# Two-layer sequence kernel: the long branch's second half per sequence, inside the If of its middle product

## The edit

In groups 4 to 7 the 512-column `high_product` goes. Each sequence has a test at which TensorE, for the long branch, runs its own 128-column product into the same place, then one section of layer 1 (`output` or `hidden`), then waits for the activations and runs the middle product; for the other branches it runs that section of layer 1 alone, whose first matmul raises the semaphore `hi_done` in the product's place. The section thus stands in both arms of the If. ScalarE runs four 128x128 activations in place of one 128x512 for all sequences of these groups, whatever their branch, and its order changes with TensorE's. `last_product` moves behind the next group's first `hidden`, and the registers of the next period are loaded between the two.

```diff
--- before.py
+++ after.py
@@ -390,6 +390,9 @@
                 else:
                     nc.tensor.matmul(flat(at_hi[n][:]), w_in[:, 3, :], flat(xT[:, n % 2]), start=True, stop=True).then_inc(hi_done, 1)
 
+            def load_tile_experts(g):
+                return load_values(pe, f"pe_ex{g % 2}_", expert_of, g * G, G, E - 1)[1]
+
             def load_branches(n):
                 return load_values(pe, f"pe_br{n % 3}_", branch, n * G, G, BR - 1)
 
@@ -400,6 +403,22 @@
                     with pe.If_eq(c[j], SR):
                         nc.tensor.matmul(at_lo[n][:, j, :], w_mid[:, 0, :], h_lo[:, n % 2, j, :], start=True, stop=False)
                         nc.tensor.matmul(at_lo[n][:, j, :], w_mid[:, 1, :], h_hi[:, n % 2, j, :], start=False, stop=True)
+
+            def high_and_middle_around(n, j, c, between):
+
+
+                at = at_lo[n][:, j, :]
+                done = 4 + G * (n - 4) + j
+                with pe.If_eq(c[j], SR):
+                    pe.wait_ge(hi_ready, done)
+                    nc.tensor.matmul(p_hi[:, j, :], w_in[:, 3, :], xT[:, n % 2, j, :], start=True, stop=True).then_inc(hi_done, 1)
+                    between(False)
+                    pe.wait_ge(lo_ready, n + 1)
+                    pe.wait_ge(hi_ready, done + 1)
+                    nc.tensor.matmul(at, w_mid[:, 0, :], h_lo[:, n % 2, j, :], start=True, stop=False)
+                    nc.tensor.matmul(at, w_mid[:, 1, :], h_hi[:, n % 2, j, :], start=False, stop=True)
+                with pe.Else():
+                    between(True)
 
             def last_product(n, br):
                 if n == 1:
@@ -429,7 +448,7 @@
                     mm = nc.tensor.transpose(p_t[:, j, :], n_tok[:, n % 2, j, :], ident[:])
                 mm.then_inc(x1T_done, 2)
 
-            def hidden(i, after_mid=False):
+            def hidden(i, after_mid=False, for_hi=False):
                 pe.wait_ge(w_hid_loaded[i % SLOTS], 16 * (i // SLOTS) + 16)
                 pe.wait_ge(x1T_copied, 1 if i < 2 else 2 * (i // G) + 2)
                 if i == 1:
@@ -441,9 +460,11 @@
                                           start=True, stop=True)
                     if k == 0 and after_mid:
                         mm.then_inc(mid_passed, 1)
+                    if k == 0 and for_hi:
+                        mm.then_inc(hi_done, 1)
                 mm.then_inc(hid_done, 1)
 
-            def output(i, e, after_mid=False):
+            def output(i, e, after_mid=False, for_hi=False):
                 out_at = p_last[:, 0, :] if i == N - 1 else p_out[i // 2 % 2][:, i % 2, :]
                 if i < G:
                     pe.wait_ge(wo_early_loaded[i], 16)
@@ -508,6 +531,8 @@
             transpose_x(4)
             mid_product(3, c3)
             hidden(4, after_mid=True)
+            next_ex = load_tile_experts(1)
+            next_branches = load_branches(4)
             last_product(3, br3)
             output(3, None)
             pe.wait_ge(xT_copied, 6)
@@ -515,37 +540,41 @@
             for g in range(1, NG):
                 n = g + LEAD
                 i = g * G
-                _, ex = load_values(pe, "pe_ex", expert_of, i, G, E - 1)
-                if n < NG:
-                    c, br = load_branches(n)
-                hidden(i + 1)
+                ex, (c, br) = next_ex, next_branches
                 if n < NG:
                     first_product(n)
-                output(i, ex[0])
-                if n < NG:
-                    high_product(n)
-                hidden(i + 2)
-                if n + 1 < NG:
-                    pe.wait_ge(x1T_copied, 2 * n - 2)
-                    transpose_x(n + 1)
-                output(i + 1, ex[1])
-                if n < NG:
-                    mid_product(n, c)
-                elif n == NG + 1:
-                    pe.wait_ge(x1T_copied, 2 * NG - 2)
-                    transpose_n(NG - 1)
-                hidden(i + 3, after_mid=n < NG)
-                if n < NG:
+                    hidden(i + 1)
+                    high_and_middle_around(n, 0, c, lambda alone: output(i, ex[0], for_hi=alone))
+                    high_and_middle_around(n, 1, c, lambda alone: hidden(i + 2, for_hi=alone))
+                    if n + 1 < NG:
+                        pe.wait_ge(x1T_copied, 2 * n - 2)
+                        transpose_x(n + 1)
+                    high_and_middle_around(n, 2, c, lambda alone: output(i + 1, ex[1], for_hi=alone))
                     if n + 1 < NG:
                         pe.wait_ge(xT_copied, 2 * n)
                     else:
                         pe.wait_ge(x1T_copied, 2 * n - 2)
                     transpose_n(n - 1)
-                output(i + 2, ex[2])
-                if n < NG:
+                    high_and_middle_around(n, 3, c, lambda alone: hidden(i + 3, for_hi=alone))
+                    output(i + 2, ex[2], after_mid=True)
+                    hidden(i + G)
+                    next_ex = load_tile_experts(g + 1)
+                    if n + 1 < NG:
+                        next_branches = load_branches(n + 1)
                     last_product(n, br)
-                if i + G < N:
-                    hidden(i + G)
+                else:
+                    hidden(i + 1)
+                    output(i, ex[0])
+                    hidden(i + 2)
+                    output(i + 1, ex[1])
+                    if n == NG + 1:
+                        pe.wait_ge(x1T_copied, 2 * NG - 2)
+                        transpose_n(NG - 1)
+                    hidden(i + 3)
+                    output(i + 2, ex[2])
+                    if i + G < N:
+                        hidden(i + G)
+                        next_ex = load_tile_experts(g + 1)
                 output(i + 3, ex[3])
 
         @block.scalar
@@ -572,6 +601,10 @@
             def gelu_hi(n):
                 act.wait_ge(hi_done, n + 1)
                 nc.scalar.activation(h_hi[:, n % 2], at_hi[n][:], ACT.Gelu, bias=cols0[:, SR_HI:SR_HI + 1]).then_inc(hi_ready, 1)
+
+            def gelu_hi_of(n, j):
+                act.wait_ge(hi_done, 4 + G * (n - 4) + j + 1)
+                nc.scalar.activation(h_hi[:, n % 2, j, :], p_hi[:, j, :], ACT.Gelu, bias=cols0[:, SR_HI:SR_HI + 1]).then_inc(hi_ready, 1)
 
             def gelu_fin(n):
                 _, br = load_values(act, "act_br", branch, n * G, G, BR - 1)
@@ -633,20 +666,25 @@
             for g in range(1, NG):
                 n = g + LEAD
                 i = g * G
-                gelu_hidden(i + 1, ex[1])
                 if n < NG:
                     gelu_lo(n)
-                    gelu_hi(n)
-                gelu_hidden(i + 2, ex[2])
-                if n + 1 < NG:
-                    copy_xT(n + 1)
-                if n < NG:
+                    gelu_hi_of(n, 0)
+                    gelu_hidden(i + 1, ex[1])
+                    gelu_hi_of(n, 1)
+                    if n + 1 < NG:
+                        copy_xT(n + 1)
+                    gelu_hi_of(n, 2)
+                    gelu_hidden(i + 2, ex[2])
+                    gelu_hi_of(n, 3)
+                    copy_x1T(n - 1)
                     gelu_fin(n)
-                elif n == NG + 1:
-                    copy_x1T(NG - 1)
-                gelu_hidden(i + 3, ex[3])
-                if n < NG:
-                    copy_x1T(n - 1)
+                    gelu_hidden(i + 3, ex[3])
+                else:
+                    gelu_hidden(i + 1, ex[1])
+                    gelu_hidden(i + 2, ex[2])
+                    if n == NG + 1:
+                        copy_x1T(NG - 1)
+                    gelu_hidden(i + 3, ex[3])
                 if i + G < N:
                     _, ex = load_values(act, "act_ex", expert_of, i + G, G, E - 1)
                     gelu_hidden(i + G, ex[0])
```

## The program it belongs to

```python
# layer 0, branch picked per sequence
out_nr  = gelu(x @ w1_nr + b1_nr) @ w2_nr + b2_nr            # condition 0
out_tsr = gelu(x @ w1_tsr + b1_tsr) @ w2_tsr + b2_tsr        # condition 1
h = gelu(x @ w1_sr + b1_sr)                                  # condition 2: 128 -> 256
h = gelu(h @ w2_sr + b2_sr)                                  #              256 -> 128
out_sr = h @ w3_sr + b3_sr
x = layernorm(x + select(condition, out_nr, out_tsr, out_sr)) * gamma + beta
# layer 1, expert picked per sequence
h = gelu(x @ Wi[expert_idx] + bi[expert_idx])                # 128 -> 512
r = h @ Wo[expert_idx] + bo[expert_idx] + x                  # 512 -> 128
out = layernorm(r) * gamma[expert_idx] + beta[expert_idx]
```

## Baseline

| | before |
|---|---|
| median of three runs, us | 107.76 |
| range, us | 105.67 to 107.9 |
| time of the profiled execution, us | 106.12 |
| its span in the profile, us | 103.9 |
| TensorE busy in the span | 95.4 us, 92% |
| ScalarE busy | 66.2 us, 64% |
| VectorE busy | 68.2 us, 66% |
| GpSimd busy | 65.1 us, 63% |
| chain that ended last, TensorE's share | 78% |
| granted TensorE clock | 0.999 |

### Its profile

The page is one execution under the profiler, slowest core; times in us unless marked ns, Lnnn a source line. Parts: engine busy times, 40 slices in busy tenths (PEclk is TensorE's granted clock), DMA queues, the critical chain, the costliest instruction groups (busy, mean ns, idle before and its releaser), DMA issues.

```text
span 103.9 us, 3202 instructions
## 1 busy us (share of the span) xinstructions
PE 95.4 (92%) x770; PEld 88.7 (85%) x770; DVE 68.2 (66%) x273; ACT 66.2 (64%) x194; POOL 65.1 (63%) x135
## 2 busy tenths in 40 slices
PE   4889968999999999999999999999999999999920
PEld 4668738999689989998999899997999999999910
DVE  2058279929564947595559825692858987739891
ACT  1544858864946859675885678675866675866600
POOL 4009864589599596849692987369705985724260
PEclk9999999999999999999999999999999999999999
DMA  2999999899999687793355332561465533030311
GB/s 71 278 307 298 257 379 350 329 399 429 372 336 277 162 291 223 249 324 110 99 159 154 106 84 55 173 164 38 116 190 132 180 105 102 5 101 0 101 50 51
DMA packets 18163, 19.75 MB, mean 190 GB/s; under 512 B 1634, under 2 KB 12898, under 8 KB 18018
## 3 DMA queue, kind: packets, MB, share of 16 engines
q1 hardware_dynamic: 17856, 19.29, 59.8%
q10 hardware_dynamic: 290, 0.27, 1.0%
HBM read 17.45 MB, written 2.10 MB: 188 GB/s over the span
## 4 chain that ended last, share of the span: by engine, by line
PE 78%; DVE 6%; ACT 5%; DMA 4%; issue 3%; SPq 1%; POOLq 1%; ACTq 1%; POOL 0%; DVEq 0%
PE p_hid L440 27%; PE p_out L458 24%; PE p_last L411 7%; PE p_lo L380 4%; PE p_hi L391 4%; DMA tok<-in_x_dram 4%; PE p_t L429 3%; PE p_lo L401 2%; PE p_t L365 2%; PE p_lo L402 2%; ACT hidT L599 1%; DVE stats L687 1%; SPq L217 1%; PE p_out L380 1%; ACT h_fin L582 1%
## 5 line engine op out<-in xcount | busy, mean ns | idle before, releaser
L599 ACT ACTIVATE hidT<-p_hid,b_hid 128x128 f32<-128x128 f32 x128 | 36.7, 372 | 15.8 <-PE p_hid L440 15.4
L440 PE MATMUL p_hid<-x1T,w_hid 128*128 128x128 f32 x256 | 34.0, 276 | 0.6 <-ACT x1T L588 0.3
L440 PEld LDWEIGHTS p_hid<-x1T,w_hid 128*128 128x128 f32 x256 | 31.4, 192 | 3.0 <-issue 2.9
L458 PE MATMUL p_out<-wo_sb,hidT 128*128 x216 | 28.5, 275 | 0.0
L458 PEld LDWEIGHTS p_out<-wo_sb,hidT 128*128 128x128 f32 x216 | 26.3, 192 | 0.0
L275 POOL TENSOR_TENSOR tok<-tok,b_last 128x128 f32<-128x128 f32 x32 | 13.5, 455 | 5.8 <-DMA b_last<-in_rows_dram 5.8
L301 POOL TENSOR_TENSOR tok<-tok,bo_row 128x128 f32<-128x128 f32 x32 | 13.9, 464 | 1.8 <-DVE bo_row L778 1.8
L727 DVE TENSOR_TENSOR tok<-p_out,tok 128x256 f32<-128x256 f32 x15 | 6.3, 422 | 12.4 <-PE p_out L458 11.8
L310 POOL TENSOR_TENSOR rstd<-var,minus_half 128x2 f32<-128x2 f32 x15 | 10.7, 712 | 2.2
L720 DVE TENSOR_SCALAR n_tok<-tok,mv,rstd 128x128 f32<-128x128 f32 x28 | 9.0, 384 | 3.7 <-POOL rstd L282 3.7
L582 ACT ACTIVATE h_fin<-p_lo,b_fin 128x128 f32<-128x128 f32 x28 | 8.1, 367 | 5.1 <-PE p_hid L440 2.5
(11 more groups left out here) (87 smaller groups left out, 121.7 us busy)
## 6 DMA issues: line engine op xcount, KB each, us to landing
w_hid<-in_wi_dram SPq DMA_DIRECT2D x32, 256.0 KB, 3.4
wo_sb<-in_wo_dram SPq DMA_DIRECT2D x1, 2048.0 KB, 11.9
tok<-in_x_dram SPq DMA_DIRECT2D x7, 256.0 KB, 4.8
out_dram<-tok SPq DMA_DIRECT2D x7, 256.0 KB, 3.5
w_first<-in_w_dram SPq DMA_DIRECT2D x20, 64.0 KB, 4.1
wo_early<-in_wo_dram SPq DMA_DIRECT2D x4, 256.0 KB, 6.9
bo_row<-in_rows_dram SPq DMA_DIRECT2D x1, 512.0 KB, 7.0
g_row<-in_rows_dram SPq DMA_DIRECT2D x1, 512.0 KB, 5.6
```

What stands on the lines that cost most here:

```text
L440: mm = nc.tensor.matmul(p_hid[i % 2][:, k, :], w_hid[:, i % SLOTS, k * P:(k + 1) * P], x1T[:, i, :], start=True, stop=True)
L458: mm = nc.tensor.matmul(out_at, hidT[:, i % 2, k, :], second, start=(k == 0), stop=(k == KI - 1))
L599: nc.scalar.activation(hidT[:, i % 2, k, :], p_hid[i % 2][:, k, :], ACT.Gelu, bias=b_hid[:, bass.ds(e, 1), k]).then_inc(hidT_ready, 1)
```

## Timing with the edit

The kernel now needs 2.5% less time.

The changed kernel took 103.39 us, the median of five runs (103.19 to 105.6), beside 105.78 us for the kernel before. The ratio is 0.9754, with a 95% interval of 0.9723 to 0.9786: faster by 2.5%, about 2.6 us by the ratio and 2.4 us between the two medians. Some executions of either kernel have a slower start (in one trace of the changed kernel the first product of group 0 took 1.71 us, where the trace of before has 0.89) and take about 2 us longer; two of the three times of before ahead of the prediction are of that kind, the median 107.76 among them, and the comparisons leave them out.

A forecast was written before the change was run, and what follows sets the result against it. The prediction took TensorE to bound the kernel from about 35 to 80 us. 2.77 us saved less 1.1 us of new waits gave net 1.7 us, from 107.76 to 106.1 us, range 104.0 to 108.4.

The forecast's parts named there:

- the bound: From about 35 to 80 us TensorE, busy 44.71 of 45 us, sets the time as long as ScalarE keeps pace.
- three long sequences: Three of the sixteen sequences in groups 4 to 7 take the long branch, each getting a 128-column product of 0.22 us.
- the removed work: Batched products of groups 4 to 7: 3.44 us out, 0.67 us back, a saving of 2.77 us, all on the path.
- the jumps over long arms: Sixteen jumps in groups 4 to 7: mostly hidden; if each starved TensorE by 0.3 us, 4.8 us, about 110 us.
- new waits on ScalarE: Small activations wait for TensorE's next section in a tighter order: 0.2 to 0.4 us a group, about 1.1 us in all.
- the old tests leave no gap in the chain: The kernel before shows no gap at its tests, taken as the reason that the new jumps are mostly hidden.
- the fear: ScalarE's order gets fuller and tighter: about 0.8 us more a group, some 8.9 us of work in about 10 us.
- loading the registers of the next period early: Register loads moved ahead of the next period: claimed to save next to nothing.
- The base: Starting time of the kernel before, 107.76 us, from which the net saving was subtracted.

## Afterwards

### Why the prediction had the direction right and the size wrong

**The main cause.** The kernel became 2.5% faster, about 2.6 us, because TensorE, which runs almost without a break from 34 us on, lost 2.77 us of product work: four batched products of 0.86 us went, and three of 0.22 us came. With the batched product and its one activation put back in the new order, the stretch from group 4's first product to the last output took 2.80 us longer (62.83 us where the changed kernel takes 60.03). When the thirteen sequences that need no such product were given one all the same, 2.9 us of TensorE work, the time was that of the kernel before (ratio 0.9999).

**What held.** The prediction took TensorE for the bound, counted three long sequences and priced the removed work at 2.77 us; the traces show each of these pieces at the forecast length. It also held that the jumps over long arms would be mostly hidden: group 4, with none of the long branch, runs a period of 9.86 us in sections of 0.89, and with the branch numbers written into the program instead of all sixteen tests the traced stretch shortened by 0.4 us only. The Trainium skill, page "Advanced Engine Details and Errata", section "Control Flow Timing", gives about 108 ns for a compare-and-branch and 51 ns for a plain branch. The traces here differ: on TensorE's sequencer the changed kernel's tests and jumps are recorded at 68 to 336 ns, the middle one at 210. Whether that time counts depends on where they stand: four of them cost nothing behind queued sections, while in the kernel before, where four of about 0.2 us stood in a row behind a late wait, writing the branch numbers into the program made it 1.05% faster.

**The term that was mis-sized.** The prediction gave back 1.1 us of the 2.77 us for new waits on ScalarE, so that 1.7 us were left. The changed kernel does lose 0.9 us to delays, of which about 0.3 us is waiting for activations and about 0.4 us comes with tests and loads. But the kernel before lost 0.69 us of its own, in group 4 and group 7, to four tests in a row behind a batched activation, and the change removed that. The prediction said that the old tests leave no gap in the chain; it had read that chain from 41 to 60 us only, and both places lie outside of that window (a hidden section of 1.07 us at 39.55 and one of 1.13 us at 72.91). Net, the change gives back 0.2 us and not 1.1.

**How near the fear was.** The prediction feared that ScalarE would fall behind in its fuller and tighter order. It does sixteen small activations in 6.1 us where four large ones took 2.8, as forecast, and they cost almost nothing: with thirteen of the sixteen left out, the stretch behind group 4's first product shortened by 0.2 us only. With each done twice, 6.3 us more, the whole gain was gone (ratio 0.9997). So ScalarE had slack for this change and for little more.

**The step that failed outright.** The prediction said that loading the registers of the next period early saves next to nothing. With the loads back at the period's start the changed kernel took as long as the kernel before (ratio 1.0007): three times TensorE stood for 0.60 to 0.66 us and its next section took 0.24 us longer. Yet in the old order the same move gains nothing (ratio 1.0039). So it is the place that decides what the loads cost. They were covered in the old order, where the activations for the output ahead of them were done 1.3 us before that output began, and both loads were over as it began. In the new order those activations are done just as the output begins, the second load starts when the output has ended, and TensorE runs dry. So the parts of the change belong together: the early loads alone, or the product per sequence in the new order without them, gain nothing, and the new order and the early loads with the batched product made the kernel 1.5% slower than before. The product per sequence in the old order was not run.

**The base.** The forecast of 106.1 us was taken from a median of 107.76 us. Two of its three times were about 2 us above the third, 105.67, the profiled execution beside them read 106.12, and in the comparison the kernel before took 105.78. Of the 2.7 us between the forecast and the measured 103.39, 2.0 us are this base and 0.7 us the mis-sized term. From 105.78 the same saving of 1.7 us gives 104.1, just above the lower bound of the range, 104.0; the measured time lies below it because of that term.

**What remains.** With the loads behind the period's first hidden section and group 4's weights fetched earlier, the kernel took 0.9721 of the time of before (0.9684 to 0.9759), and 0.3 us less than the changed kernel in the traced stretch. Why the batched product in the new order was 1.5% slower, where the trace of its fastest execution shows only 0.25 us, is open.

### What to carry to other kernels

On an engine that runs without a break, work taken away is worth its length in the chain, but search the whole stretch of the kernel before for sections longer than their kind: what the old form loses is part of the gain. When sections change places, look at how early each section's data is ready: here register loads and tests were free only where the engine's next work had already been handed over. Take the base of a forecast from the profiled execution and the lowest times, not from a median of few.

### What was not expected of the hardware

A load of four register values is recorded at about 0.33 us on TensorE's sequencer, and two of them at a place with no queued work cost 0.65 us of standing and 0.24 us of a stretched section; behind queued work they cost nothing. A test on a register is recorded there at about 0.2 us, and four in a row took 1.04 us, longer than a section of 0.89 us covers. Group 4's first product, moved 0.9 us earlier, met the end of a 64 KB transfer queued behind a 2 MB one; in one run TensorE waited 1.4 us for it.
